# Moving one round's products with V from the tenth slot of a batch to the first slot of the next

### What does this kernel compute?

```python
def attention(q, k, v):                      # q = layernorm(x), k = v = ctx
    qh, kh, vh = heads(q @ w_q + b_q), heads(k @ w_k + b_k), heads(v @ w_v + b_v)
    score = einsum('bhqd,bhkd->bhqk', qh, kh) / sqrt(16)
    score = where(causal, score, -inf)
    attn = softmax(score, axis=-2)           # over the queries
    return heads_joined(einsum('bhqk,bhkd->bhqd', attn, vh)) @ w_o + b_o

def ffn(x):
    chosen = argmax(x @ gate_w.T, axis=-1)   # one of 8 experts
    return x + expert_w[chosen] @ x

x = x + tanh(g_xattn) * attention(layernorm(x), ctx, ctx)
x = x + tanh(g_ffn) * ffn(layernorm(x))
```

### What was edited?

The products with V of round 7 (the eighth round of ten) are taken out of the tenth slot, where they stood between the scores of round 9 and the Q projection of the next batch. They are put into the first slot of the next batch, between the two halves of xhat's transposes. The products of round 8, which stood there, now come behind the second half. In the last batch the products of the batch before go between an expert's transposes and round 8's products; its own round 7 keeps its place in the tenth slot.

```diff
@@ first_iteration
                 scores(0, 9, True)
-                times_v(0, 7)
                 project(1, Q1)
 
             def iteration(b):
                 c, f = b + 1, b - 1
                 scores(b, 0, False)
                 transpose_xhat(c, 0)
+                times_v(f, 7)
+                transpose_xhat(c, 1)
                 times_v(f, 8)
-                transpose_xhat(c, 1)
 
                 scores(b, 1, False)
                 times_v(f, 9)
@@ iteration, tenth slot
                 scores(b, 9, False)
-                times_v(b, 7)
                 project(c, Q1)
```

### Where does the old version spend its time?

The page is one execution under the profiler, slowest core; times in us unless marked ns, Lnnn a source line. Parts: engine busy times, 40 slices in busy tenths (PEclk is TensorE's granted clock), DMA queues, the critical chain, the costliest instruction groups (busy, mean ns, idle before and its releaser), DMA issues.

```text
span 443.8 us, 13091 instructions
## 1 busy us (share of the span) xinstructions
PE 393.0 (89%) x4094; PEld 233.0 (53%) x4094; DVE 320.8 (72%) x1041; ACT 331.7 (75%) x1171; POOL 212.9 (48%) x419
## 2 busy tenths in 40 slices
PE   3888999999999999999999999999988979859980
PEld 2454545564556455645564556455645546638860
DVE  4497858796879687878787878677879994642330
ACT  2278889798979797979797979887978796437730
POOL 5062371548244824571457155712371247575773
PEclk9999999999999999999999999999999999998995
DMA  7810221131113211321132021300130121466630
GB/s 254 269 36 13 73 76 35 49 96 44 54 50 92 55 41 53 89 57 38 56 86 69 27 58 37 88 8 13 34 96 1 52 60 62 132 223 194 181 120 26
DMA packets 41166, 34.37 MB, mean 77 GB/s; under 512 B 19718, under 2 KB 37263, under 8 KB 41136
## 3 DMA queue, kind: packets, MB, share of 16 engines
q1 hardware_dynamic: 36016, 24.10, 19.9%
q0 software_dynamic: 3456, 8.60, 5.4%
q10 hardware_dynamic: 1664, 1.32, 0.9%
HBM read 17.00 MB, written 10.57 MB: 62 GB/s over the span
## 4 chain that ended last, share of the span: by engine, by line
PE 53%; issue 13%; ACT 11%; DVE 10%; POOL 6%; DMA 3%; ACTq 1%; SPq 0%; POOLq 0%; DVEq 0%
PE scores_ps L855 14%; ACT probs L1178 8%; PE attn_ps L892 7%; DVE neg_max L1457 7%; PE scores_ps L1033 6%; PE misc_ps L747 6%; PE misc_ps L779 6%; PE misc_ps L766 6%; PE scores_ps L871 2%; PE misc_ps L702 2%; POOL out_x L682 2%; POOL v_scaled L620 2%; DMA wk<-in_L_xattn_w_k 1%; PE scores_ps L1015 1%; PE scores_ps L747 1%
## 5 line engine op out<-in xcount | busy, mean ns | idle before, releaser
L1178 ACT ACTIVATE probs<-scores_ps,neg_max 128x192 f32<-128x192 f32 (+7 forms) x512 | 251.1, 510 | 49.2 <-DVE neg_max L1457 44.1
L1457 DVE TENSOR_REDUCE neg_max<-scores_ps 128x1 f32<-128x192 f32 (+7 forms) x512 | 207.9, 443 | 60.7 <-PE scores_ps L871 60.0
L855 PE MATMUL scores_ps<-queriesT,keys 32*128 32x512 f32 (+7 forms) x1024 | 104.2, 446 | 10.8 <-ACT probs L1178 9.7
L1178 ACT ACTIVATION_READ_ACCUMULATOR probs<-scores_ps,neg_max 128x1 f32 x512 | 109.2, 213 | 0.0
L604 POOL TENSOR_TENSOR z_parted<-head_half,z_inv 128x16 f32<-128x16 f32 (+1 forms) x80 | 16.9, 211 | 164.6 <-DVE z_inv L1464 164.0
L892 PE MATMUL attn_ps<-probs,v_scaled 128*32 128x512 f32 (+7 forms) x1024 | 78.7, 414 | 1.4 <-POOL v_scaled L620 1.4
L855 PEld LDWEIGHTS scores_ps<-queriesT,keys 32*128 32x128 f32 x1024 | 47.9, 184 | 50.6 <-ACT probs L1178 42.9
L620 POOL TENSOR_TENSOR v_scaled<-v_rows,z_parted 128x128 f32<-128x128 f32 x128 | 49.6, 403 | 16.3 <-POOL z_parted L604 14.0
L1033 PE MATMUL scores_ps<-expertT,hT 128*128 x156 | 42.7, 398 | 7.5 <-ACT hT L1152 6.8
L871 PEld LDWEIGHTS scores_ps<-causal_bf,mask_rows 32*128 32x128 bf16 x640 | 23.3, 93 | 23.3 <-issue 13.2
L682 POOL DMA_INDIRECT out_x<-probs x30 | 29.4, 980 | 12.1 <-issue 6.4
(11 more groups left out here) (194 smaller groups left out, 465.4 us busy)
## 6 DMA issues: line engine op xcount, KB each, us to landing
ctx_in<-in_ctx SPq DMA_DIRECT2D x8, 512.0 KB, 3.5
probs<-regions SPq DMA_DIRECT2D x30, 130.0 KB, 2.6
x_ring<-in_x SPq DMA_DIRECT2D x7, 512.0 KB, 3.8
keys<-stage SPq DMA_DIRECT2D x112, 32.0 KB, 2.1
queriesT<-stage SPq DMA_DIRECT2D x14, 256.0 KB, 2.4
expert_rows<-in_L_ffn_expert_w SPq DMA_DIRECT2D x1, 2048.0 KB, 12.9
x_ring<-regions SPq DMA_DIRECT2D x9, 130.0 KB, 2.1
regions<-padding ACTq DMA_DIRECT2D x4, 130.0 KB
```

The source lines that it names most:

```text
L855: product = nc.tensor.matmul(score_columns(tiles[g] + m, queries(kb)), keys[h][rows, kb].rearrange("p s k -> p (s k)"), queriesT[h][rows, ...
L1178: nc.scalar.activation(probs[:, slot, g, 0:L], score_columns(n, L), ACT.Exp, bias=neg_max[:, slot, g:g + 1], accum_out=z_sum[:, slot, g:g ...
L1457: nc.vector.tensor_reduce(neg_max[:, blk % RING, g:g + 1], score_columns(n, queries(KEY_BLOCKS[blk % NKB])), AX_X, ALU.max, negate=True).t ...
```

### How long did it take before?

| | |
|---|---|
| median of 3 runs | 447.92 us (447.32 to 450.53) |
| profiled execution, its own time | 445.58 us |
| its span, first to last instruction | 443.8 us |
| TensorE matmul busy | 393.0 us (89%) |
| ScalarE busy | 331.7 us (75%) |
| VectorE busy | 320.8 us (72%) |
| GpSimd busy | 212.9 us (48%) |
| mean granted clock of TensorE | 0.985 |
| chain that ended last | PE 53%, issue 13%, ACT 11%, DVE 10%, POOL 6%, DMA 3% |

### What was predicted before the run?

TensorE was taken to bound most of a batch, with TensorE, ScalarE and VectorE alternating as last to arrive at its boundary. Removal gained nothing; 7 x 0.28 = 2.0 us of added delay gave 449.9 us, range 447.3 to 452.8.

### Faster or slower?

Slower: a run takes 0.85% more time than it did.

The change makes the kernel slower, by under 1%: 451.38 us (median of 20 runs, 448.54 to 453.46) beside 447.22 us before (median of 20 runs, 445.36 to 450.74). The ratio is 1.0085, with a 95% interval of 1.0067 to 1.0104 (an estimate over the runs, so not exactly the quotient of the two medians).

The account below looks back on a forecast made before the run.

Parts of the forecast that it names:

- the removal buys nothing: Tenth slot: Q projection still waits for ScalarE's copy, so TensorE's wait grows from 0.53 to about 1.6 us.
- 0.28 us of the added 1.07 us would be left at each boundary: Second slot: scores start 1.07 us later, end near 245.19 instead of 244.91 us, leaving 0.28 us on the path.
- the 1.15 us that had been read from another round: Second slot: sixteen scores in a stretch, their exponential ready, were to take 1.15 us, from 244.04 to near 245.19.
- seven equal boundaries: All seven batch boundaries: each delayed 0.28 us, not made up by later slots, 2.0 us in all.

### Why was the prediction right in its mechanism, and where it was too small?

The main cause: about 1 us of products was put into the first slot of a batch, on the path to the second slot's scores, and taken out of a place where TensorE was going to wait anyway. Over the seven batch boundaries this adds 2.94 us by the traces, of the 4.16 us between the medians (451.38 and 447.22 us). Runs at the same granted clock agree, 450.02 us (4 runs) beside 447.01 us (14 runs). With the products of the ninth round put behind the second slot's scores in addition, so that the first slot was as short as before, the kernel took 446.09 us beside 446.61 us before, and the loss was gone.

- The prediction said that the removal buys nothing, because the Q projection waits for ScalarE's copy of the K projection. That was right. The wait grew from 0.53 to 1.54 us (about 1.6 us was predicted). With those products left in the tenth slot of the kernel before but cut to 64 columns, the wait grew to 1.17 us, and the period of a batch and the time stayed (446.89 us beside 446.61 us). The Trainium skill, "Perfetto Trace Analysis", section "Optimization Strategies", says that where the matmul engine is idle for other engines, those engines on the critical path are to be made faster. The trace agrees as far as ScalarE's copy, and not TensorE's work, set the start of the projection with 1.17 us of idle as with 0.53 us; no run here made ScalarE faster.
- It said that 0.28 us of the added 1.07 us would be left at each boundary, the rest being absorbed because ten of the second slot's scores had waited until 243.67 us for an exponential. That was right, and a little small: 0.35 us (2.09 us over six boundaries). The added products took 1.00 us from start to start, not 1.07. The second slot's sixteen scores took 1.26 us in one piece and not the 1.15 us that had been read from another round. That round has columns of 192 and 320; this one has 64 and 448.
- It counted seven equal boundaries, 7 x 0.28 = 2.0 us. This is the term that was mis-sized. The boundary to the last batch has no such wait to absorb anything: TensorE waits there 1.09 us for VectorE in the first slot already, and the second slot's sixteen scores ran without a gap even before the change. There the products put in 0.87 us and 0.85 us of it arrived, so the sum should have been 6 x 0.35 + 0.85 = 2.94 us.
- It named no change of clock. The medians of 20 runs differ by 4.16 us, and what is above 2.94 us goes with the granted clock: over 32 runs of the changed kernel (medians 451.38 and 450.85 us) it was 0.9763 on average, over 35 runs of the kernel before 0.9795. A fall of 0.0033 goes with 1.2 us by the slope of the 35 runs, 351 us for a clock of 1. That the longer wait in the tenth slot causes this is not borne out. With that slot's products cut short (wait 1.17 us) the mean clock was 0.9799, and with the ninth round's products behind the second slot's scores (wait 1.53 us) it was 0.9812. With the wait filled by a second copy of the products, and the first slot still long, it was 0.9779, which lies between the two kernels and, with a standard error of 0.0008, decides nothing. In the profiled execution of the changed kernel, too, the clock stayed at 1.00 over the six periods with their waits of 1.54 us. Its fall to 0.50 near 342 us, behind the last boundary, needs no long first slot either: the kernel with the products cut short has the same fall at the same place, 0.50 from 338 to 340 us of its trace. Why the changed kernel had the lower clock stays open.

The measured 451.38 us lies 1.5 us above the predicted 449.9 us and inside the predicted range of 447.3 to 452.8 us. That it comes so near is in part luck: the forecast started from 447.92 us, the median of three runs, and the kernel before took 447.22 us over 20. The slowdown itself was forecast as 2.0 us, and measured as 4.16 us.

### What carries over to other kernels?

Before work is moved from one slot to another, look at the wait that follows each of the two places: an engine that stands still right behind the work gets nothing from its removal, and the new place costs only what the next wait behind it doesn't take up. That wait must be read for every kind of boundary, the first and the last too; here the loop's boundaries took up 0.65 of 1.00 us and the last one hardly any. A neighbouring slot can be free of cost altogether: behind the scores of the second slot the same products put in 0.86 us and cost nothing that the traces show, because the third slot's scores waited for ScalarE anyway.

### What did the runs show of the hardware that was not expected?

The same instructions with the same waits just before them ran at either level of TensorE's clock. At 41 us, ahead of anything that the change touches, sixteen products with V took 1.07 us in the profiled execution before and 1.70 us in the one after:

```profile
40.47 0.63 PE L702 MATMUL misc_ps<-identity,ctx_in 128*128 128x128 f32 x4 [0.31 <-ACT gateT L1204]
41.03 1.07 PE L892 MATMUL attn_ps<-probs,v_scaled 128*32 128x128 f32 x16
```

```profile
40.39 0.63 PE L702 MATMUL misc_ps<-identity,ctx_in 128*128 128x128 f32 x4 [0.31 <-ACT gateT L1204]
40.95 1.70 PE L892 MATMUL attn_ps<-probs,v_scaled 128*32 128x128 f32 x16
```

In both, TensorE had waited 0.31 us just before, and 0.93 us some 2 us earlier. Most of the spread of a kernel's runs goes with the mean granted clock (a straight line through the 35 runs of the kernel before leaves 15% of the variance): they went from 444.76 us at a clock of 0.986 to 450.47 us at 0.972. The Trainium skill, "TensorE: Matmul & The Clock Gate", section "What's actually happening", says of the clock's rise at the start of a kernel that the number of matmuls at the lower level differs from run to run. The fall at 41 us differs between these two executions in the same way, in the middle of a kernel. So a profiled pair whose clocks differ (0.985 and 0.974 here) shows a difference, 6.5 us, that is more than twice the 2.94 us which the change itself made, and such a pair is compared by stretches at full clock.
